# Seeding the output sums of a selective scan with u*D from ScalarE instead of a TensorE matmul

## The chip, the cores and the metric

The kernel runs on one core of a Trainium2 chip. The metric is the device time of one launch in microseconds (us), from the first to the last instruction of the core and what lies around them. A core has five engines with a queue each: TensorE (PE; the loads of its weights are shown as PEld), VectorE (DVE), ScalarE (ACT), GpSimd (POOL) and SyncE (SP, which here only starts transfers). Each works off its own queue in order, and they wait for each other by semaphores.

## The reference, cut to what matters

A batch of 128 sequences of 128 tokens with 192 channels goes through three selective-scan mixers, then gated attention, banded attention and an MLP, in float32. The mixers take most of the time. One of them does this for its 384 inner channels and 16 states (`u` is the convolved and activated input):

```
deltaA = jnp.exp(delta[..., None] * A)
dBu = delta[..., None] * Bm[:, :, None, :] * u[..., None]
_, h = jax.lax.associative_scan(comb, (deltaA, dBu), axis=1)     # h[t] = deltaA[t]*h[t-1] + dBu[t]
y = jnp.einsum('bldn,bln->bld', h, Cm)
return y + u * D                                                 # then: y * silu(res) @ out_proj_w
```

The change touches the last line alone: how `u * D` gets into the sum over the 16 states.

## The kernel before, in words

The batch is cut into 16 rounds. A round has two sets of four sequences, so 4 x 128 = 512 columns, and three mixers for each set: six **groups**, numbered k = 0 to 5 (set k % 2, mixer k // 2). Channels lie on partitions, in three blocks of 128 (m = 0, 1, 2). A group is 48 **beats**: beat x works on state n = x // 3 and block m = x % 3. All engines run the same list of beats in software pipeline; what a beat means on each of them is written out by hand:

- ACT, two beats ahead, makes the decay exp(delta*A) of a beat into one of two PSUM banks dA (`decays`, L866). It may fill a bank only when the scan two beats earlier has read it.
- POOL, three beats ahead, makes the scan's input w*B into `state` (`make_input`, L719), and two beats behind multiplies the scanned state by C for blocks 1 and 2 (`weigh`, L727).
- DVE does the scan of the beat (L1084) and the multiplication by C for block 0 (L1094).
- PE, three beats behind, adds the weighed state to the sum of its block by a matmul with the identity (`scan_sums`, L432). There is one PSUM bank of sums for each block, `y_sum[m]`.

Around this loop lie, at fixed beats, the work that ends the group before (`post`) and that which prepares the group after (`before`). `post`: at beats 2, 3, 4 DVE multiplies the three finished sums into `gate` (L1108), which frees the banks (semaphore `y_free`). At beats 5 and 6 PE does the out projection in two halves (L443), each of which DVE adds to the residual at beats 6 and 8 (L1098). `before`: at beats 8 and 9 DVE takes the statistics for the next normalisation (L1124, L1128), at beat 10 POOL adds to the variance (L732, L735), and ACT, POOL, PE follow with root, Newton step, normalised x, its transposition (L400) and the in projection (L406). At beat 22 ACT makes `u` for the group after.

A third stream is the **tail** of a set: attention and MLP of the round before, spread over the six groups. In group 1 it is the last scores of the banded attention (PE L560 and L487, ACT L974, DVE L1176, PE L502), in group 3 that attention's projections of queries and keys (PE L406 with q_w and k_w, ACT L848). In the first round the first five groups have no tail. Within a beat each engine does its parts in a fixed order: ACT first the decays, then `before`, then the tail; PE first `post`, then `before`, the tail, and `scan_sums` last.

What PE makes for `post`, `before` and the tail goes through two PSUM banks called `side`, in turn: a fill waits until the fill two places earlier was read (`free`).

`u*D` is added by PE as the first matmul of each sum: `skips` holds nine 128x128 matrices with D on their diagonal (made once by POOL at the start, L817), and at x = 0, 1, 2 of a group `scan_sums` waits for `y_free` and runs

```
pe.matmul(y_sum[m][:, :], skips[:, l * MB + m, :], u[:, m, :], start=True, stop=False)      # L427
```

before the first state of that block. A float32 matmul is two records in the trace, one behind the other.

## Time and profile before

| | |
|---|---|
| median of 3 runs | 12291.17 us (12290.74 to 12330.18) |
| the profiled execution | 12300.72 us, of which the span of the instructions is 12299.0 us |
| PE busy | 10450.2 us, 85% of the span |
| POOL busy | 9888.6 us, 80% |
| DVE busy | 9174.5 us, 75% |
| ACT busy | 7041.9 us, 57% |
| granted TensorE clock, mean | 0.91 of full |

The busy shares are means over stages with different limits: none of the engines is full all the time, and in each stage another one is. So they don't tell what 0.3 ms of PE work less is worth; that has to be read where the work stands, from the instructions ahead of it and behind it. PE's busy time counts the whole of each matmul, though one starts before the one ahead has ended; the distance from start to start is what a matmul costs PE.

In rows of a timeline stand the start and the duration in us, the instruction, and in brackets how long its engine had been idle before it and who ended that. In rows of a stretch stand its start and end, its length, the busy time of PE, PEld, DVE, ACT and POOL (with the number of instructions), the granted clock, and the DMA engines' share and GB/s.

### The profile page before, as it was taken

The numbers are of one execution on the slowest core, as the hardware profiler recorded it, in microseconds if no ns is written. First come the engines' busy times: TensorE is split into PE (matmuls) and PEld (weight loads), VectorE is DVE, ScalarE is ACT, GpSimd is POOL, SyncE is SP. The second block draws the span as 40 slices with busy tenths as digits, with TensorE's granted clock in tenths as the row PEclk, the third lists the DMA queues.
The fourth block names the chain that finished last, engine by engine and source line by source line (L and its number), as shares of the span: only waits on it lengthen the run. The fifth ranks groups of instructions, "written<-read, shape, count | busy, mean of one in ns | idle before, by whom it ended". The sixth has DMA issues, their size and how long they took to land. (4 is left out here: it accounts for less than half of the span.)

```text
span 12299.0 us, 153766 instructions
## 1 busy us (share of the span) xinstructions
PE 10450.2 (85%) x33580; PEld 5462.0 (44%) x33612; DVE 9174.5 (75%) x12055; ACT 7041.9 (57%) x12653; POOL 9888.6 (80%) x9217
## 2 busy tenths in 40 slices
PE   5788888888888888888888888888888888888887
PEld 2344444444444444444444444444444444444446
DVE  6777877777777777777778777777777777777771
ACT  4555565655656555555555655556565555555553
POOL 7987887878888888887888878788887888878870
PEclk8899999999999999999999999999999999999996
DMA  3222222222222222222222222222222222222220
GB/s 81 78 73 67 74 72 68 73 68 75 72 69 73 67 73 71 70 74 65 75 69 73 72 68 72 68 75 71 70 72 69 73 72 69 74 66 74 69 67 3
DMA packets 493070, 855.83 MB, mean 70 GB/s; under 512 B 71002, under 2 KB 92224, under 8 KB 492000
## 3 DMA queue, kind: packets, MB, share of 16 engines
q1 hardware_dynamic: 485472, 830.98, 22.1%
q0 software_dynamic: 6528, 13.38, 0.6%
q8 instruction: 330, 5.41, 0.2%
q14 instruction: 740, 6.06, 0.2%
HBM read 825.20 MB, written 18.94 MB: 69 GB/s over the span
## 5 line engine op out<-in xcount | busy, mean ns | idle before, releaser
L719 POOL TENSOR_TENSOR state<-w,bw 128x512 f32<-128x512 f32 x4611 | 5804.2, 1272 | 116.8 <-PE y_sum L432 81.9
L432 PE MATMUL y_sum<-state,ident 128*128 128x512 f32 x9216 | 5047.7, 655 | 299.8 <-POOL state L727 250.6
L727 POOL TENSOR_TENSOR state<-state,cw 128x512 f32<-128x512 f32 x3072 | 3908.9, 1272 | 1432.7 <-DVE state L1084 1429.5
L866 ACT ACTIVATE dA<-delta,decay 128x512 f32<-128x512 f32 x4610 | 3171.0, 690 | 2951.4 <-DVE state L1084 1743.4
L1084 DVE TENSOR_TENSOR_SCAN state<-dA,state 128x512 f32<-128x512 f32 x3072 | 3656.1, 1211 | 548.1 <-ACT dA L866 529.7
L432 PEld LDWEIGHTS y_sum<-state,ident 128*128 128x128 f32 x9216 | 1705.9, 206 | 1844.4 <-issue 1235.1
L1084 DVE TENSOR_TENSOR_SCAN dA<-dA,state 128x512 f32<-128x512 f32 x1536 | 1866.1, 1215 | 244.4 <-ACT dA L866 216.7
L406 PE MATMUL side<-xT,in_w 96*128 96x512 f32 x2328 | 1227.7, 653 | 220.8 <-DVE u L1149 131.0
L1094 DVE TENSOR_TENSOR state<-dA,cw 128x512 f32<-128x512 f32 x1536 | 1062.5, 692 | 160.7 <-DVE dA L1084 0.5
L1176 DVE TENSOR_REDUCE least<-side 128x4 f32<-128x512 f32 x480 | 330.0, 688 | 915.5 <-PE side L560 860.9
L1149 DVE SCALAR_TENSOR_TENSOR u<-side,conv_w,u 128x508 f32<-128x508 f32 (+2 forms) x873 | 647.5, 742 | 415.3 <-ACT u L924 394.4
L406 PEld LDWEIGHTS side<-xT,in_w 96*128 96x128 f32 x2328 | 466.3, 209 | 927.5 <-issue 618.0
L502 PEld LDWEIGHTS outputs<-vv,probsT 128*128 128x128 f32 x3840 | 549.9, 212 | 325.7 <-issue 218.6
L560 PEld LDWEIGHTS side<-qk 32*128 32x128 f32 x3072 | 419.4, 208 | 388.1 <-issue 316.5
L560 PE MATMUL side<-qk 32*128 32x128 f32 x3072 | 495.2, 306 | 105.5 <-DVE u L1149 52.2
L974 ACT ACTIVATE probs<-side,least 128x128 f32<-128x128 f32 x1920 | 542.9, 367 | 51.0 <-DVE least L1176 50.8
L502 PE MATMUL outputs<-vv,probsT 128*128 128x17 f32 (+1 forms) x3840 | 543.7, 278 | 32.3 <-ACT probsT L848 29.4
L400 PE MATMUL side<-ident,mixed 128*96 128x128 f32 x1280 | 227.7, 309 | 324.1 <-ACT mixed L898 299.2
L400 PE MATMUL side<-ident,w 128*96 128x128 f32 x776 | 169.4, 360 | 329.3 <-ACT w L896 174.2
L487 PEld LDWEIGHTS side<-ident,probs 128*128 128x128 f32 x1920 | 267.1, 161 | 374.7 <-issue 237.4
L443 PEld LDWEIGHTS side<-out_w,gate 128*128 128x128 f32 x2304 | 382.4, 190 | 103.3 <-issue 86.0
L462 PE MATMUL side<-u,x_w 128*44 128x512 f32 x582 | 305.9, 668 | 134.8 <-ACT u L935 134.8
(160 smaller groups left out, 11354.9 us busy)
## 6 DMA issues: line engine op xcount, KB each, us to landing
bw<-bc_dram SPq DMA_DIRECT2D x1539, 256.0 KB, 3.2
cw<-bc_dram SPq DMA_DIRECT2D x1537, 256.0 KB, 3.1
out_dram<-ht SPq DMA_DIRECT2D x32, 384.0 KB, 2.8
bc_dram<-x_dbl SPq DMA_DIRECT2D x97, 64.0 KB, 1.6
fetched<-in_emb_dram,rows_now POOLq DMA_INDIRECT x136, 3.5
in_w<-in_in_w_dram SPq DMA_DIRECT2D x1, 1152.0 KB
in_w<-in_in_w_dram SPq DMA_DIRECT2D x1, 576.0 KB
out_w<-in_out_w_dram SPq DMA_DIRECT2D x1, 576.0 KB
```

Of the source, the lines that this page charges most:

```text
L400: ins = pe.transpose(tile[0:KC, b * T:(b + 1) * T], src[:, b, k * KC:(k + 1) * KC], ident[:, :])
L406: ins = pe.matmul(tile[0:m, :], weight(k), src[0:KC, k, :], start=k == 0, stop=k == CH - 1)
L432: pe.matmul(y_sum[m][:, :], ident[:, :], state[n % HRS][:, m, :], start=False, stop=n == NS - 1).then_inc(summed, 1)
L502: ins = pe.matmul(outputs[:, at * width:(at + 1) * width], probsT[(t0 + a) % 2][:, b, :], vv[:, b, a * width:(a + 1) * width], start=True, ...
L560: ins = pe.matmul(tile[:, at], qk[rows_, g, at], qk[rows_, HGS + g, at], start=True, stop=True)
L719: pool.tensor_tensor(state[n % HRS][:, m, :], w[s][:, m, :], bw[row % ROWS][:, :], ALU.mult).then_inc(in_ready, 1)
L727: pool.tensor_tensor(state[n % HRS][:, m, :], state[n % HRS][:, m, :], cw[row % ROWS][:, :], ALU.mult).then_inc(weighed, 1)
L866: act.activation(decays_bank(k, ("scan", x))[:, :], delta[s][:, m, :], ACT.Exp, scale=decay[:, l, m, n:n + 1]).then_inc(exp_ready, 1)
L974: ins = act.activation(probs[(t0 + a) % 2][:, b, :], tile[:, b * P:(b + 1) * P], ACT.Exp, bias=least[:, (t0 + a) % UNITS, b:b + 1], scale= ...
L1084: dve.tensor_tensor_scan(out=tile[:, :] if m < DW else to, data0=tile[:, :], data1=to, initial=0.0, op0=ALU.mult, op1=ALU.add).then_inc(sc ...
L1094: dve.tensor_tensor(state[n % HRS][:, m, :], tile[:, :], cw[row % ROWS][:, :], ALU.mult).then_inc(first_weighed, 1)
L1149: ins = dve.scalar_tensor_tensor(out=acc[:, :, lag:T], in0=x[:, :, 0:T - lag], scalar=conv_w[:, l, m, 3 - lag:4 - lag], in1=acc[:, :, lag: ...
```

## The change

ACT writes u*D into the banks of the sums, with D as the per-partition scale of a copy (`seed`), at beats 2, 3 and 4 behind that beat's decays. It waits there for `u_ready` and for `y_free` of its block. PE's L427 is gone; the first state of a block waits for `seeded` and is added, like all others, without the flag that starts a sum anew. So that the banks add from the first, PE fills each of them once at the start of the program by a matmul of the identity with 512 columns of out_w, and ACT waits for that (`sums_open`). `skips` and POOL's L817 are gone. What ACT waits for before it overwrites `u` (at beat 16) is now its own `seeded`.

```diff
-        skips = sb("skips", [P, L * MB, P])
@@ scan_sums, PE
                 n, m = divmod(x, MB)
-                if n == 0:
-                    pe.wait_ge(y_free, upto(i, SLOTS * MB, (k - 1) * MB + m + 1))
-                    pe.matmul(y_sum[m][:, :], skips[:, l * MB + m, :], u[:, m, :], start=True, stop=False)
                 if m < DW:
                     pe.wait_ge(first_weighed, upto(i, SLOTS * NS * DW, (k * NS + n) * DW + m + 1))
                 else:
                     pe.wait_ge(weighed, upto(i, SLOTS * NS * PW, (k * NS + n) * PW + m - DW + 1))
-                pe.matmul(y_sum[m][:, :], ident[:, :], state[n % HRS][:, m, :], start=False, stop=n == NS - 1
-                          ).then_inc(summed, 1)
+                if x == first_sum[m]:
+                    pe.wait_ge(seeded, upto(i, SLOTS * MB, k * MB + m + 1))
+                pe.matmul(y_sum[m][:, :], ident[:, :], state[n % HRS][:, m, :], start=False, stop=n == NS - 1,
+                          skip_group_check=True).then_inc(summed, 1)
@@ start of PE
             pe.wait_ge(set_up, 1)
-            pe.wait_ge(diag_set, 1)
+            pe.wait_ge(loaded, LOADED)
             pe.wait_ge(consts, 2)
+
+            for d in range(MB):
+                ins = pe.matmul(y_sum[d][:, :], ident[:, :], out_w[:, :, :, :].rearrange("p l m c -> p (l m c)")[:, 0:N],
+                                start=True, stop=True)
+            ins.then_inc(sums_open, 1)
@@ start of POOL
-            pool.wait_ge(loaded, LOADED)
-            pool.affine_select(out=skips[:, :, :], in_=skip[:, :].unsqueeze(2).broadcast_to([P, L * MB, P]),
-                               compare_op=ALU.is_equal, fill=0.0, base=0, pattern=[[0, L * MB], [-1, P]],
-                               channel_multiplier=1).then_inc(diag_set, 1)
@@ ACT
+            def seed(k, m):
+                _, s, l = group_of(k)
+                act.wait_ge(u_ready, upto(i, SLOTS, k + 1))
+                act.wait_ge(y_free, upto(i, SLOTS * MB, (k - 1) * MB + m + 1))
+                act.activation(y_sum[m][:, :], u[:, m, :], ACT.Copy, scale=skip[:, l * MB + m:l * MB + m + 1]).then_inc(seeded, 1)
@@ before, ACT, beat 16
                     if m == 0:
-                        act.wait_ge(summed, upto(i, SLOTS * BEATS, (k - 1) * BEATS + MB))
+                        act.wait_ge(seeded, upto(i, SLOTS * MB, k * MB))
@@ the loop over beats, ACT
                             decays(k_, x)
+                        if part != "last" and k >= 0 and beat in SEED:
+                            seed(k, SEED.index(beat))
                         if part != "last":
                             before(k, beat)
@@ start of ACT
             act.preload_act_table_set(EXP_SET)
+            act.wait_ge(sums_open, 1)
```

`SEED = (2, 3, 4)` and `first_sum = range(MB)`, so block m is seeded at beat 2 + m and first added to at x = m.

## Rows read from the trace of the kernel before

**Rows 1.** Groups of instructions by line and shape: count | busy us, mean ns | idle before.

```profile
L427 PE MATMUL y_sum<-u,skips 128*128 128x512 f32 x576 | 304.7, 611 | 19.5 <-DVE gate L1108 19.5
L866 ACT ACTIVATE dA<-delta,decay 128x512 f32<-128x512 f32 x4610 | 3171.0, 690 | 2951.4 <-DVE state L1084 1743.4 <-DVE state L1094 1195.2
L875 ACT ACTIVATE dA<-spare 128x512 f32<-128x512 f32 x291 | 174.3, 599 | 138.6 <-DVE state L1084 138.0
L924 ACT ACTIVATE u<-side,conv_b,conv_w 128x512 f32<-128x512 f32 x291 | 225.3, 774 | 297.8 <-PE side L406 295.5
```

**Rows 2.** Beats 0 to 15 of groups 1, 2, 3, 5: length, busy us by engine, clock.

```profile
6120.20:6153.90 33.70, 31.28 (x145) 20.19 (x145) 29.58 (x42) 19.34 (x43) 30.15 (x31) 0.97 0.24 69
6235.80:6270.50 34.70, 32.05 (x119) 17.98 (x118) 29.73 (x53) 17.94 (x36) 33.06 (x40) 1.00 0.31 90
6358.20:6401.30 43.10, 38.83 (x129) 22.20 (x130) 28.48 (x38) 21.05 (x41) 35.28 (x35) 0.94 0.21 62
6618.10:6651.30 33.20, 21.66 (x63) 10.96 (x64) 28.59 (x45) 13.73 (x24) 32.49 (x35) 0.93 0.27 80
```

**Rows 3.** Timeline of POOL, beat 10 of groups 1, 2 and 3 (start, duration).

```profile
6144.87 0.20 POOL L732 TENSOR_TENSOR step<-mean_var 128x4 f32<-128x4 f32 x1 [2.92 <-DVE mean_var L1128]
...
6260.54 0.20 POOL L732 TENSOR_TENSOR step<-mean_var 128x4 f32<-128x4 f32 x1
...
6389.59 0.23 POOL L735 TENSOR_SCALAR var<-mean_var 128x4 f32<-128x4 f32 x1 [4.72 <-DVE mean_var L1128]
```

**Rows 4.** Timeline of PE, start of group 3.

```profile
6359.84 1.08 PE L400 MATMUL side<-ident,mixed 128*96 128x128 f32 x4 [7.46 <-ACT mixed L898]
6360.72 1.91 PE L432 MATMUL y_sum<-state,ident 128*128 128x512 f32 x2
...
6373.79 1.02 PE L427 MATMUL y_sum<-u,skips 128*128 128x512 f32 x2
6374.65 1.02 PE L432 MATMUL y_sum<-state,ident 128*128 128x512 f32 x2
...
6382.61 2.11 PE L443 MATMUL side<-out_w,gate 128*128 128x192 f32 x12
```

**Rows 5.** Timeline of DVE, beats 4 to 9 of groups 1, 2 and 3.

```profile
6130.01 0.67 DVE L1108 TENSOR_TENSOR gate<-y_sum,gate 128x512 f32<-128x512 f32 x1
...
6140.17 0.56 DVE L1098 TENSOR_TENSOR h<-h,side 128x384 f32<-128x384 f32 x1 [0.93 <-PE side L443]
...
6259.24 0.25 DVE L1128 BATCH_NORM_AGGREGATE mean_var<-stats 128x2 f32<-128x6 f32 x2
...
6384.76 0.55 DVE L1098 TENSOR_TENSOR h<-h,side 128x384 f32<-128x384 f32 x1 [2.59 <-PE side L443]
```

**Rows 6.** Timeline of PE, beats 5 and 6 of group 1.

```profile
6133.07 2.11 PE L443 MATMUL side<-out_w,gate 128*128 128x192 f32 x12
...
6136.20 1.13 PE L427 MATMUL y_sum<-u,skips 128*128 128x512 f32 x2
6137.16 1.02 PE L432 MATMUL y_sum<-state,ident 128*128 128x512 f32 x2
6138.02 2.11 PE L443 MATMUL side<-out_w,gate 128*128 128x192 f32 x12
```

**Rows 7.** Timeline of ACT, beat 4 of group 1 and beat 5 of group 3.

```profile
6130.12 0.69 ACT L866 ACTIVATE dA<-delta,decay 128x512 f32<-128x512 f32 x1 [1.63 <-DVE state L1084]
6130.75 1.12 ACT L974 ACTIVATE probs<-side,least 128x128 f32<-128x128 f32 x4
...
6374.13 0.69 ACT L866 ACTIVATE dA<-delta,decay 128x512 f32<-128x512 f32 x1 [1.45 <-DVE state L1084]
```

**Rows 8.** Timeline of ACT, start of the program.

```profile
46.05 1.28 ACT L1052 ACT_TABLE_LOAD   x1 [2.58 <-DVE decay L1337]
49.01 0.20 ACT L890 ACTIVATE log_var<-var 128x4 f32<-128x4 f32 x1 [1.68 <-POOL var L735]
```

**Rows 9.** The first half of group 2's stretch, columns as in Rows 2.

```profile
6235.80:6252.50 16.70, 14.05 (x43) 6.89 (x42) 16.08 (x25) 8.71 (x16) 15.98 (x20) 1.00 0.38 119
```

More of the change, by code:

```diff
@@ L30 @@
 Y = (2, 3, 4)
+SEED = (2, 3, 4)
 OUT = (5, 6)
@@ L227, in tower @@
         cw_loaded = [sem(f"cw_loaded{x}") for x in range(ROWS)]
-        consts, consts_dve, log_a_capped, log_a, set_up, diag_set, rows_ready, rows_picked = map(
-            sem, ("consts", "consts_dve", "log_a_capped", "log_a", "set_up", "diag_set", "rows_ready", "rows_picked"))
+        consts, consts_dve, log_a_capped, log_a, set_up, sums_open, rows_ready, rows_picked = map(
+            sem, ("consts", "consts_dve", "log_a_capped", "log_a", "set_up", "sums_open", "rows_ready", "rows_picked"))
         gate_pool, gate_dve, gate_sp = map(sem, ("gate_pool", "gate_dve", "gate_sp"))
@@ L238, in tower @@
             sem, ("stat_ready", "var_ready", "root_ready", "rstd_ready", "xn_ready"))
-        tap_ready, u_ready, gate_ready, soft_ready, w_ready, delta_set = map(
-            sem, ("tap_ready", "u_ready", "gate_ready", "soft_ready", "w_ready", "delta_set"))
+        seeded, tap_ready, u_ready, gate_ready, soft_ready, w_ready, delta_set = map(
+            sem, ("seeded", "tap_ready", "u_ready", "gate_ready", "soft_ready", "w_ready", "delta_set"))
         t_stat, t_var, t_root, t_rstd, t_xn = map(sem, ("t_stat", "t_var", "t_root", "t_rstd", "t_xn"))
@@ L337, in behind @@
             return (k, beat - lag) if beat >= lag else (k - 1, beat - lag + BEATS)
+        first_sum = range(MB)
         turns = []
```

## The prediction, made before the result

> **What bounds the kernel now.** I looked at the groups of instructions by line first, for what the removed and the added work cost [rows 1]; then at the six groups of one round by stretches, since the page shows no engine full on average [rows 2]; then, engine by engine, at the timeline of the beats that the change touches. The reader is to see three things.
>
> First, PE loses 288 float32 matmuls, the 576 records of L427 [rows 1]. They stand at beats 3, 4 and 5 of each of the 96 groups, ahead of and between the two halves of the out projection L443. So only the stretch from a group's first beat to its statistics at beats 8 and 9 can gain directly.
>
> Second, what ends that stretch is POOL's step at beat 10, since all that follows (root, normalised x, in projection, convolution, next u) hangs on it, and POOL's inputs for the scans queue behind it. In groups 1 and 3 POOL stands there and waits for DVE's statistics, 2.92 and 4.72 us [rows 3]. In group 2 it comes to that step with no wait at all, and in groups 2 and 5 it is busy 33.06 of 34.70 and 32.49 of 33.20 us [rows 2, 3]; the same stretches of groups 0 and 4 look like these. There POOL's own 1.27 us instructions set the pace, and neither PE nor DVE can shorten it.
>
> Third, where POOL waits, it is PE that is late. In group 3 PE sits idle 7.46 us for the tail's normalised x and then runs without a gap to the second L443; DVE waits 2.59 us for that half [rows 4, 5]. In group 1 DVE waits 0.93 us for it [rows 5].
>
> **What goes, by group.** What an L427 costs PE is its distance to the next start: 6374.65 - 6373.79 = 0.86 us at full clock [rows 4]. Three are 2.58 us a group, 288 are 248 us, and that would be the gain if PE were the bound everywhere.
>
> *Group 3.* All three stand in the unbroken stretch between L400 and the second L443 [rows 4]. Without them that L443 starts at 6382.61 - 2.58 = 6380.03 and DVE's addition moves from 6384.76 to 6382.2, with it the statistics and POOL's L735. POOL waited 4.72 us, so 2.1 us of its wait are left and all 2.58 us arrive. The seeds should be there in time: DVE frees the banks at beats 2 to 4 and PE, three beats behind, first adds at beats 3 to 5, so each seed has about a beat, and ACT waits for others at just this point [rows 7]. ACT's reads of queries and keys out of `side` end a fill's time before they are asked for, so these banks don't bind. Gain 2.58 us.
>
> *Group 1.* Here another wait comes up. The first L443 fills the `side` bank from which ACT's L974 of beat 4 reads the scores, and L974 ends at 6130.75 + 1.12 = 6131.87, 1.20 us before L443 starts [rows 6, 7]. L974 now stands behind the third seed in ACT's queue. That seed waits for y_free, which comes at 6130.01 + 0.67 = 6130.68 [rows 5], when ACT is still in the decay of 6130.12 to 6130.81 [rows 7]; so the wait itself costs nothing, but the seed's 0.6 to 0.8 us push L974 to an end at about 6132.6. PE, two L427 ahead, would be ready for L443 at 6133.07 - 1.72 = 6131.35 and now waits for L974: the first half gains 6133.07 - 6132.6 = about 0.45 instead of 1.72 us. Behind it the third L427 goes too: 6137.16 - 6136.20 = 0.96 us [rows 6]. Second half and statistics: 0.45 + 0.96 = 1.4 us earlier, which POOL's 2.92 us of wait let through. Bounds: with a seed of 0.60 us it is 1.55, of 0.77 us 1.35.
>
> *Groups 0, 2, 4, 5.* Zero, because POOL hides it [rows 2]. If PE were late there for once, the most that could come is 0.86 us for each L427 behind which it had been late.
>
> *The first round* has no tail beside its first five groups, so PE has no full stretch there; counted as zero. 15 rounds are left: 15 x (2.58 + 1.4) = 59.7 us.
>
> **What is added.** *The seeds*: 288 activations of 128x512 from SBUF into PSUM with a scale that is a tile. The trace has no copy like this; the nearest are 599 ns (L875: to PSUM, scale a number) and 774 ns (L924: two operands that are tiles) [rows 1]. I take 690 ns, that of L866, which has the same kinds of operand and the same destination [rows 1]: 199 us more for ACT, busy 13.73 to 21.05 us of stretches of 33 to 43 us [rows 2]. Behind a seed in ACT's queue stands the decay of the next beat, for which DVE waits. Its cover is ACT's own wait for DVE: the decay of beat 5 in group 3 came after 1.45 us of idleness [rows 7]. A seed waits for DVE's L1108, which follows the scan that also releases that beat's decay, so decay and L1108 run side by side (0.69 and 0.67 us) and the seed starts as the decay ends, while DVE is in its next scan of 1.2 us. Where the tail gives ACT nothing at beats 2 to 4 (groups 0, 4, 5) the seed is done before the next bank dA is free: zero. Gone cover would cost 0.69 us for each seed.
>
> *PE's new wait*: the first states of a block wait for `seeded`; behind them stand the out projection and the tail. Before, PE waited for y_free and then spent 0.86 us in L427; now it waits for y_free plus a seed of 0.69 us, hand-over included about the same. Where PE is right on DVE's heels, as in group 2, nothing is gained or lost.
>
> *The start*: ACT waits for three opening matmuls. PE can begin them when the set-up ends, 46.05 [rows 8]. At half clock such a pair lasts 1.91 us, as in the first L432 after the idle time [rows 4], with starts some 1.7 us apart: 2 x 1.7 + 1.9 = 5.3, so they end at about 51.4, and ACT's L890 goes from 49.01 [rows 8] to 51.4: 2.4 us later, once, on a serial path. POOL's L817 lay beside the set-up and saves nothing. No transfer is added or moved, nor passes anything on SP's or POOL's queue.
>
> *The clock.* In group 2's stretch PE is busy 14.05 of 16.70 us, and the granted clock is full, 1.00 [rows 9]; in group 5, where it is busy 21.66 of 33.20 us, the mean is still 0.93 [rows 2]. So I price the loss of 2.58 us of matmul a group at nothing. The Trainium skill, "TensorE: Matmul & The Clock Gate", HAM oscillation, speaks against that: activity releases the throttle, and a PE that rests between its bursts finds itself at half rate in the next one. By it the sum would be smaller, as in the rival on the clock below.
>
> **Sum.** 59.7 - 2.4 = 57.3 us. The profiled execution took 12300.72 us; less 57.3 it is 12243.4. The median of the runs shown is 12291.17, 9.55 us under it, so I forecast 12291.17 - 57.3 = 12233.9, in round figures 12234 us, 0.47% faster. Less or more than 0.5% (61 us) is about what a measurement of this kernel can tell from no change; the forecast lies just on the near side.
>
> **Rivals.**
>
> *PE was the bound in more places than I count.* Group 1 then gains its full 2.58 us (if L974 isn't what L443 waits for) and group 2 some 0.86: 15 x 6.0 - 2.4 = 88 us, 12203 us. For: DVE waits for L443 in groups 1 and 3 [rows 5], and the first-half stretch of group 2 is nearly as full of PE work [rows 9]. Against: POOL comes to beat 10 without a wait in group 2 [rows 3].
>
> *Hidden anyway.* What the stretch gains is given back at the next wait that another engine sets, and only the start is left, or the part of group 3: 12250 to 12294, about 12275. For: POOL's margin in group 1 is only 1.5 us after the gain [rows 3]. Against: all engines are late by the same amount behind beat 10, so the lead should travel on.
>
> *The clock falls.* Place: group 2, beats 4 to 7, where PE already rests and now rests more. At half clock the two L443 of 2.11 us each cost 4.2 us more. The third L427 gives back 0.86, and DVE's statistics end at 6259.24 + 0.25 = 6259.49, 1.05 us before POOL asks for them [rows 3, 5]. So 4.2 - 0.86 - 1.05 = 2.3 us a round are lost: 12234 + 15 x 2.3 = 12269. For: the pair at 1.91 us after 7.46 us of rest [rows 4]. Against: the full clock in this very stretch [rows 9]. The rule behind it is that of the Trainium skill's page cited above.
>
> *Slower: ACT becomes what DVE waits for.* Place: beats 2 to 6 of every group. If the seeds don't fit into ACT's waits, the next decays, and DVE's scans with them, come later by the seed. One seed of three on the path is 96 x 0.69 = 66 us, two 132, three 199. It turns the gain into a loss from 57.3 / 96 = 0.6 us a group on, so with one seed it is even; with two it is 12234 + 132 = 12366, 0.6% slower. For: it is an in-order queue with two banks of decays only. Against: idle times of 1.63 and 1.45 us ahead of decays at just these beats [rows 7].
>
> **How the numbers follow.** Forecast 0.47 (its own range 12215 to 12255), PE the bound in more places 0.20, hidden 0.15, clock 0.10, ACT 0.08. Faster by over 0.5% is under 12229.7: all of the second case and a third of the first, 0.36. Slower by over 0.5%: the ACT case with two seeds or more and a little for what I don't see, 0.10. The rest, 0.54, is no change that can be told. The range takes in the first four cases whole and a little beyond the second: 12185 to 12300.
>
> **What would show it.** Right: DVE's L1098 at beat 8 of group 3 waits about as long as before or less and POOL's wait at L735 falls from 4.72 to some 2.1 us; in group 1 POOL's wait falls from 2.92 to some 1.5 us, and the first L443 starts right behind L974; groups 0, 2, 4, 5 keep their lengths to 0.3 us; seeds last about 0.69 us; PE's busy time falls by some 250 to 300 us. Wrong: group lengths that grow; idle time of DVE for decays at beats 4 to 7; L974 not at the first L443's start; a granted clock under 1.0 in the first half of group 2.

## The result, and the profile after

The changed kernel takes 12181.12 us, the median of 4 runs (12176.7 to 12184.3), against 12300.3 us (12290.74 to 12330.18) for the kernel before, of which one run more is counted here than in the table ahead of the prediction: ratio 0.9899, 95% interval 0.988 to 0.9917. It is 119 us faster where 57 were forecast, and just outside the range (12185 to 12300). The profiled execution took 12176.70 us (span 12174.9), with a mean granted clock of 0.917 instead of 0.910. The busy line of its page:

```profile
PE 10120.2 (83%) x33042; PEld 5283.5 (43%) x33042; DVE 9171.8 (75%) x12055; ACT 7224.2 (59%) x12941; POOL 9878.7 (81%) x9216
```

PE is busy 330 us less, ACT 182 us more, DVE and POOL as before.

The lines of the changed kernel are some higher than before: decays L869 (was L866), scan L1096, sums L434 (L432), out projection L445 (L443), exps of the scores L983 (L974), DVE's L1110 (L1098), POOL's variance L739 and L742 (L732 and L735). The seeds are L896.

What was forecast step by step is there. First the groups by line of the changed kernel (count | busy us, mean ns | idle before), which answer to [rows 1]: a seed lasts 689 ns, that of a decay, as assumed, and PE waits 108 us in all for seeds.

```profile
L434 PE MATMUL y_sum<-state,ident 128*128 128x512 f32 x9216 | 5000.2, 650 | 427.5 <-POOL state L734 278.5 <-ACT y_sum L896 108.1 <-issue 24.9
L869 ACT ACTIVATE dA<-delta,decay 128x512 f32<-128x512 f32 x4610 | 3171.5, 690 | 2722.7 <-DVE state L1096 1591.5 <-DVE state L1106 1113.7 <-issue 2.4
L896 ACT ACTIVATE y_sum<-u,skip 128x512 f32<-128x512 f32 x288 | 198.6, 689 | 15.7 <-DVE gate L1120 15.7
```

The timeline of PE at the start of group 3 answers to [rows 4]. The rest of 7.46 us is the same, the stretch behind it is as full, and the matmuls by `skips` are gone from it. The second L445 starts 20.32 us after L403, where it was 22.77: 2.45 us earlier.

```profile
6300.90 1.08 PE L403 MATMUL side<-ident,mixed 128*96 128x128 f32 x4 [7.46 <-ACT mixed L907]
...
6314.97 1.88 PE L434 MATMUL y_sum<-state,ident 128*128 128x512 f32 x4
6316.69 2.11 PE L445 MATMUL side<-out_w,gate 128*128 128x192 f32 x12
...
6321.22 2.11 PE L445 MATMUL side<-out_w,gate 128*128 128x192 f32 x12
```

ACT at beat 4 of group 1 answers to [rows 7]: the third seed stands between the decay and the exps L983, which start 1.27 us after the decay instead of 0.63.

```profile
6068.30 0.69 ACT L869 ACTIVATE dA<-delta,decay 128x512 f32<-128x512 f32 x1 [1.02 <-DVE state L1096]
6068.94 0.69 ACT L896 ACTIVATE y_sum<-u,skip 128x512 f32<-128x512 f32 x1
6069.57 1.12 ACT L983 ACTIVATE probs<-side,least 128x128 f32<-128x128 f32 x4
```

PE at the same place (compare [rows 6]) now waits for those exps, as the forecast said it would:

```profile
6070.84 2.19 PE L445 MATMUL side<-out_w,gate 128*128 128x192 f32 x12 [1.15 <-ACT probs L983]
...
6075.00 2.11 PE L445 MATMUL side<-out_w,gate 128*128 128x192 f32 x12
```

POOL at beat 10 of groups 1, 2 and 3 answers to [rows 3]: the waits are 1.74, none and 2.38 us instead of 2.92, none and 4.72.

```profile
6081.86 0.20 POOL L739 TENSOR_TENSOR step<-mean_var 128x4 f32<-128x4 f32 x1 [1.74 <-DVE mean_var L1140]
...
6197.98 0.20 POOL L739 TENSOR_TENSOR step<-mean_var 128x4 f32<-128x4 f32 x1
...
6328.20 0.23 POOL L742 TENSOR_SCALAR var<-mean_var 128x4 f32<-128x4 f32 x1 [2.38 <-DVE mean_var L1140]
```

ACT at the start (compare [rows 8]) goes on at 51.37 instead of 49.01 us, behind the three opening matmuls:

```profile
51.37 0.20 ACT L899 ACTIVATE log_var<-var 128x4 f32<-128x4 f32 x1 [4.27 <-PE y_sum L623]
```

In what follows, "earlier at beat 9" means that the scan of beat 9 starts so much sooner after the group's first scan; "half clock" is a granted TensorE clock of 1.2 GHz, "full clock" one of 2.4 GHz. These steps make 2.43 us a round in group 3 and 1.19 in group 1 by beat 9 (medians over 13 rounds), so 15 x 3.62 - 2.3 = 52 us. The other 67 us come from elsewhere. Some 9 of them are group 4's, which is 0.59 us earlier at beat 9 and still 0.61 at its end. Most of the rest comes after beat 9, from stretches in which the change touches nothing, above all in group 3, which ends 9.25 us earlier. Group 3 of one round in five stretches (beats 0 to 8, 9 to 15, 16 to 23, 24 to 31, 32 to 47; columns as in [rows 2], the clock third from the end, behind POOL), the kernel before:

```profile
6358.24:6386.45 28.21, 26.61 (x79) 14.69 (x80) 16.40 (x23) 12.18 (x21) 26.57 (x22) 0.91 0.26 78
6386.45:6401.33 14.88, 12.25 (x51) 7.51 (x51) 12.07 (x17) 8.86 (x20) 8.70 (x13) 0.99 0.12 30
6401.33:6431.78 30.45, 26.12 (x95) 14.70 (x93) 19.07 (x24) 14.42 (x30) 21.80 (x19) 0.84 0.20 69
6431.78:6462.84 31.06, 27.01 (x90) 13.16 (x90) 15.95 (x20) 22.20 (x41) 19.09 (x16) 0.89 0.18 54
6462.84:6500.06 37.22, 34.81 (x136) 20.82 (x134) 30.31 (x37) 23.17 (x51) 28.70 (x24) 0.82 0.22 67
```

and the changed kernel:

```profile
6299.29:6325.05 25.76, 24.15 (x73) 13.63 (x74) 16.41 (x22) 14.23 (x24) 25.76 (x22) 0.89 0.32 82
6325.05:6339.93 14.88, 12.25 (x51) 7.72 (x51) 12.08 (x17) 8.63 (x19) 9.46 (x14) 0.97 0.11 36
6339.93:6367.02 27.09, 22.93 (x96) 12.72 (x95) 18.99 (x23) 14.47 (x29) 21.74 (x19) 0.95 0.26 78
6367.02:6395.78 28.76, 24.07 (x91) 11.72 (x91) 15.95 (x19) 22.17 (x42) 19.13 (x16) 1.00 0.19 58
6395.78:6431.83 36.05, 31.29 (x135) 18.59 (x134) 30.30 (x36) 23.09 (x51) 28.69 (x24) 0.91 0.23 69
```

The first stretch is 2.45 us shorter, the second exactly as long, and the last three, with the same instructions and the same busy time of DVE, ACT and POOL, are 3.36, 2.30 and 1.17 us shorter. What differs there is the granted clock, 0.84, 0.89, 0.82 against 0.95, 1.00, 0.91, and with it PE's busy time. One place close up, beats 29 and 30, PE of the kernel before:

```profile
6455.53 1.91 PE L467 MATMUL side<-x_dbl,dt_w 12*128 12x512 f32 x2 [1.47 <-ACT probs L974]
6457.37 1.12 PE L487 MATMUL side<-ident,probs 128*128 128x128 f32 x4
6458.28 1.91 PE L432 MATMUL y_sum<-state,ident 128*128 128x512 f32 x2
6460.12 2.07 PE L560 MATMUL side<-qk 32*128 32x128 f32 x8
```

and of the changed kernel:

```profile
6390.83 1.12 PE L469 MATMUL side<-x_dbl,dt_w 12*128 12x512 f32 x2 [1.47 <-ACT probs L983]
6391.88 0.66 PE L489 MATMUL side<-ident,probs 128*128 128x128 f32 x4
6392.38 1.02 PE L434 MATMUL y_sum<-state,ident 128*128 128x512 f32 x2
6393.98 1.15 PE L562 MATMUL side<-qk 32*128 32x128 f32 x8 [0.58 <-ACT spare L955]
```

The same rest of 1.47 us ahead of the same matmul, and the work behind it once at 1.2 GHz (1.91 us for a pair), once at 2.4 GHz (1.02 to 1.12).

It goes the other way too. Group 2 in two rounds of the one trace of the changed kernel:

```profile
6173.25:6299.30 126.05, 103.84 (x316) 51.90 (x314) 101.01 (x153) 70.52 (x128) 99.88 (x99) 0.91 0.24 71
...
6914.45:7036.75 122.30, 100.56 (x316) 49.97 (x314) 101.11 (x153) 70.51 (x128) 99.74 (x99) 0.94 0.24 73
```

One program, one execution, 3.75 us apart by the clock. In the kernel before the group takes 122.4 to 122.5 us in 14 of these 15 rounds and 126.3 in one.

### The profile page after: what moved, and what is told of

Read it like the earlier page. It is cut to its first block and busy times, and to the rows that moved or that the text cites. A ratio compares the mean times of both kernels' runs of the same rounds, so it can differ in the third digit from the quotient of the medians.

```text
span 12174.9 us, 153265 instructions
## 1 busy us (share of the span) xinstructions
PE 10120.2 (83%) x33042; PEld 5283.5 (43%) x33042; DVE 9171.8 (75%) x12055; ACT 7224.2 (59%) x12941; POOL 9878.7 (81%) x9216
## 5 line engine op out<-in xcount | busy, mean ns | idle before, releaser
L434 PE MATMUL y_sum<-state,ident 128*128 128x512 f32 x9216 | 5000.2, 650 | 427.5 <-POOL state L734 278.5
L869 ACT ACTIVATE dA<-delta,decay 128x512 f32<-128x512 f32 x4610 | 3171.5, 690 | 2722.7 <-DVE state L1096 1591.5
L1096 DVE TENSOR_TENSOR_SCAN state<-dA,state 128x512 f32<-128x512 f32 x3072 | 3658.5, 1211 | 587.7 <-ACT dA L869 557.8
L434 PEld LDWEIGHTS y_sum<-state,ident 128*128 128x128 f32 x9216 | 1682.3, 205 | 1933.3 <-issue 1155.2
L1096 DVE TENSOR_TENSOR_SCAN dA<-dA,state 128x512 f32<-128x512 f32 x1536 | 1866.1, 1215 | 238.0 <-ACT dA L869 204.1
L562 PE MATMUL side<-qk 32*128 32x128 f32 x3072 | 460.4, 291 | 140.2 <-ACT probs L983 55.6
L983 ACT ACTIVATE probs<-side,least 128x128 f32<-128x128 f32 x1920 | 543.0, 367 | 51.0 <-DVE least L1188 50.8
L562 PEld LDWEIGHTS side<-qk 32*128 32x128 f32 x3072 | 388.3, 194 | 403.9 <-issue 329.1
L403 PE MATMUL side<-ident,mixed 128*96 128x128 f32 x1280 | 234.9, 316 | 350.8 <-ACT mixed L907 330.7
L445 PEld LDWEIGHTS side<-out_w,gate 128*128 128x128 f32 x2304 | 379.7, 190 | 137.2 <-issue 103.2
L445 PE MATMUL side<-out_w,gate 128*128 128x192 f32 x2304 | 411.6, 329 | 26.4 <-ACT probs L983 17.2
```

The source lines that it names most:

```text
L434: pe.matmul(y_sum[m][:, :], ident[:, :], state[n % HRS][:, m, :], start=False, stop=n == NS - 1, skip_group_check=True).then_inc(summed, 1)
L445: ins = pe.matmul(tile[:, (b % 2) * C:(b % 2 + 1) * C], gate[s][:, m, b * T:(b + 1) * T], out_w[:, l, m, :], start=m == 0, stop=m == MB - 1)
L562: ins = pe.matmul(tile[:, at], qk[rows_, g, at], qk[rows_, HGS + g, at], start=True, stop=True)
L869: act.activation(decays_bank(k, ("scan", x))[:, :], delta[s][:, m, :], ACT.Exp, scale=decay[:, l, m, n:n + 1]).then_inc(exp_ready, 1)
L983: ins = act.activation(probs[(t0 + a) % 2][:, b, :], tile[:, b * P:(b + 1) * P], ACT.Exp, bias=least[:, (t0 + a) % UNITS, b:b + 1], scale= ...
L1096: dve.tensor_tensor_scan(out=tile[:, :] if m < DW else to, data0=tile[:, :], data1=to, initial=0.0, op0=ALU.mult, op1=ALU.add).then_inc(sc ...
```

## The experiments

Theory A: the steps of the forecast are worth what they show at beat 9; the rest is which of TensorE's rests are followed by half clock, and that shifts with anything that moves the work. Theory B: the removed matmuls free TensorE in more places than I counted, and the clock plays no part. The table has the runs; the ratio is to the kernel before run beside it, a group's length is from its first scan to the next group's (median of 13 rounds of the trace), a round's the mean, "clock" the mean grant of the profiled run. "Fillers" are added matmuls of no use, explained where they first come in.

| kernel | median us (lowest to highest) | ratio, 95% interval | groups 0 to 5 | round | clock |
|---|---|---|---|---|---|
| before | 12300.3 | 1 | 129.6 115.6 122.5 141.8 118.1 119.9 | 747.5 | 0.910 |
| changed | 12181.1 | 0.9899 (0.988 to 0.9917) | 130.0 114.9 126.0 132.6 117.5 119.7 | 739.9 | 0.917 |
| no u*D | 12095.6 (12094 to 12098) | 0.9836 (0.9823 to 0.9849) | 129.7 112.2 122.2 132.3 117.4 119.9 | 733.9 | 0.920 |
| before + seeds to a spare tile | 12328.2 (12290 to 12359) | 1.0032 (1.002 to 1.0044) | as before | 747.5 | 0.911 |
| seeds in group 3 only | 12270.8 (12236 to 12319) | 0.9982 (0.9968 to 0.9995) | 134.6 ... 132.4 ... | 740 to 761 | 0.907 |
| before + 4 places filled | 12238.4 (12238 to 12250) | 0.9954 (0.9941 to 0.9967) | 129.6 115.6 122.3 138.8 118.0 119.9 | 744.9 | 0.920 |
| before + 77 fillers | 12066.1 (12053 to 12076) | 0.9805 (0.9788 to 0.9822) | 126.5 112.6 121.0 136.3 115.6 120.3 | 731.6 | 0.960 |
| changed + 77 fillers | 12027.4 (12011 to 12045) | 0.9774 (0.9756 to 0.9792) | 128.2 111.2 120.4 133.8 116.4 120.3 | 729.9 | 0.952 |
| seeds late | 12095.8 (12095 to 12098) | 0.983 (0.9814 to 0.9846) | 129.9 112.3 122.2 132.3 117.4 119.8 | 733.9 | 0.922 |
| seeds late + 77 fillers | 12022.4 (12017 to 12028) | 0.9772 (0.9756 to 0.9788) | 128.1 111.9 120.3 135.3 116.4 120.2 | 729.4 | 0.951 |
| before + idle POOL op | 12300.9 (12292 to 12310) | 1.0001 (0.9992 to 1.001) | as before | 748.8 | 0.909 |
| changed + idle POOL op | 12097.3 (12097 to 12131) | 0.9842 (0.9828 to 0.9855) | 129.9 114.9 119.8 132.1 117.4 119.8 | 733.9 | 0.920 |
| seeds late + 107 fillers | 11800.2 (11798 to 11803) | 0.9594 (0.958 to 0.9607) | 122.5 110.6 117.4 127.2 115.5 119.9 | 714.5 | 0.978 |
| before + 104 fillers | 11957.3 (11946 to 11968) | 0.9703 (0.9682 to 0.9724) | 126.1 112.4 120.7 129.8 115.6 119.9 | 724.7 | 0.973 |
| changed + 107 fillers | 11843.0 (11835 to 11855) | 0.961 (0.9589 to 0.9631) | 122.4 111.2 118.5 127.2 115.5 119.8 | 717.6 | 0.975 |
| before + 102 fillers | 11931.6 (11920 to 11943) | 0.9695 (0.9677 to 0.9713) | 125.0 112.4 120.7 129.8 115.6 120.0 | 723.5 | 0.971 |
| changed + same 102 fillers | 11852.6 (11839 to 11858) | 0.9628 (0.9611 to 0.9644) | 124.8 111.2 118.5 127.2 115.5 119.8 | 718.6 | 0.972 |

**No u*D at all.** From the changed kernel, the seeds and the term of the output that they carry are left out:

```
-    act.activation(y_sum[m][:, :], u[:, m, :], ACT.Copy, scale=skip[...]).then_inc(seeded, 1)
+    pe.matmul(y_sum[m][:, :], ident[:, :], state[n % HRS][:, m, :], start=n == 0, ...)
```

> Leaves u*D out of the sums: no matmul by the diagonals and no seed; the first state of a block waits for y_free as the diagonal matmul did. Theory A (two parts: the freed PE time itself, and which of PE's rests are followed by half clock): by beat 9 group 3 is shorter by about 2.5 us and group 1 by about 2.5 us too (1.2 in the changed kernel), since no seed stands ahead of the softmax L974; the rest of the round goes with the granted clock and isn't given by the work removed, so the time is 12150 to 12250 us. Theory B (the gain is the PE work removed, all of it, and the seeds on ScalarE cost some back): clearly faster than the changed kernel, by 15 x 1.3 us or more, under 12160 us.

Measured 12095.58 us. The steps at beat 9 are 1.83 us in group 1 and 2.57 in group 3, 4.4 a round; the round is 13.6 shorter. So the time was A's miss and B's hit, and A's 2.5 us for group 1 were 1.83, but beat 9 accounts for a third of the gain.

**The seeds alone.** The kernel before with its matmuls; ACT makes u*D as well, into a tile that nobody reads.

```
+    act.activation(idle[:, :], u[:, m, :], ACT.Copy, scale=skip[...]).then_inc(seeded, 1)
```

> Keeps the matmul by the diagonals and lets ScalarE make u*D as well, at the same beats behind the same waits, into a tile that nobody reads. Theory A: no direct cost and no gain; L974 of group 1 ends at about the start of the first L443 as that stands with the matmuls in place, groups keep the lengths of the kernel before to 0.3 us, time 12285 to 12315 us. Rival (ScalarE's own shift moves the round): group lengths differ by over 0.5 us somewhere and the time leaves 12285 to 12315 us. If seeds cost what they last: 66 to 199 us more.

In the profiled execution (12290.22 us) every group has its length of before to 0.1 us: 288 activations more on ACT cost nothing there. The median, 12328.2, is outside the 12285 to 12315 us that A gave. The other runs reach 12359 us and were not profiled; their granted clock is 0.905 to 0.908 where the profiled one has 0.911, and where they lost it is open.

**Seeds in group 3 only.**

```
+SEEDED = (3,)
-    if n == 0:
+    if n == 0 and k not in SEEDED:      # matmul by skips as before
```

> Seeds on ScalarE in group 3 alone, the matmul by the diagonals kept in the other five groups. Theory A: group 3 is 2.4 us shorter at beat 9; behind that its granted clock decides, so group 3 ends between 131 and 140 us (141.8 before, 132.6 changed) and the time is 12180 to 12260 us. Theory B (gain in proportion to the PE work removed): a sixth of the matmuls goes, so about a sixth of the 120 us: 12270 to 12285 us.

Group 3 is 2.55 us earlier at beat 9 and ends 9.4 us earlier, as in the changed kernel, yet the round goes from 740.5 to 761.2 us in turn: groups 0 and 1, whose code is that of before, are up to 5 and 11 us longer. A step of 2.5 us in one group shifts the others by more than itself, either way. The time, 12270.8 us, is in B's range and not in A's (12180 to 12260); the groups don't bear B out, since group 3 gains 9.4 us a round in the profiled execution and the others lose it all again (that execution is the slowest of the 12, 12318.9 us), but A's number missed too.

**More work for TensorE.** The kernel before with matmuls whose weights are zero, into a bank of sums that is open, at four of its rests in group 3:

```
+    for cols in FILL.get((k, beat, place), ()):
+        pe.matmul(y_sum[...][:, 0:cols], zeros[:, :], out_w[...][:, 0:cols], start=False, stop=False)
```

> The kernel before with MORE PE work: in group 3, where PE rests at beats 17, 18, 23 and 29 (1.4, 2.4, 1.7 and 1.5 us), matmuls with weights of zero into an open bank of sums, 0.86, 1.7, 1.3 and 1.3 us long, ahead of the instruction that waits. All matmuls by the diagonals stay. Theory A (half clock behind these rests is what the changed kernel escapes in group 3): the time at half clock in group 3 falls from 37.5 us a round to under 25, group 3 from 141.8 to 134 to 138 us, the time to 12190 to 12250 us. Theory B (less PE work is what makes it faster): no gain, 12290 to 12340 us.

Faster, with more work and not one instruction less: group 3 takes 138.78 us instead of 141.82, at a clock of 0.92 instead of 0.87 (a stretch of the filled kernel, columns as above). The time is in A's range; the group is not (134 to 138 us).

```profile
6332.87:6471.65 138.78, 125.70 (x460) 70.23 (x460) 93.73 (x113) 80.65 (x161) 104.86 (x92) 0.92 0.21 64
```

**Fillers at 38 rests of the round**, in both kernels:

> The kernel before, with 77 more matmuls a round (weights of zero, 59.8 us of TensorE work a round at full clock) put into 38 of TensorE's rests of 1 us and more, each about 0.8 of the rest that it stands in. Theory A (a large part of the time hangs on which rests are followed by half clock): although TensorE gets some 900 us more work over the 15 rounds, the kernel is faster than before: the half-clock time of 119.5 us a round falls under 80, rounds fall from 747.5 to between 725 and 742, time 11950 to 12220. Theory B (the clock does not matter; TensorE's work counts where TensorE is late): the fillers stand in rests, so they are free at best and cost at worst: rounds 747.5 or more, time 12290 to 12500.

> The changed kernel with the same fillers in the same rests. Theory A: with the rests filled in both kernels, the clock's part of the gain goes and the steps that were forecast are left: 2.4 us a round in group 3 and 1.2 in group 1, less the 2.3 at the start, so it is 30 to 75 us faster than the kernel before with the same fillers, not 119; half clock under 80 us a round. Theory B: the gain is in the removed matmuls alone, so the distance to the filled kernel before stays 119 us (100 to 140).

The kernel before gets 230 us faster by 900 us of added matmuls; B is out. With fillers in both, the distance is 12066.09 - 12027.39 = 38.7 us, in the range that A gave. But the clock isn't level yet (0.960 and 0.952), and group by group the two differ by 1.7 us one way and up to 2.5 the other, so this number alone shows little.

**Seeds last in their beats**, behind `before` and the tail:

```
                         if part != "last" and k >= 0 and beat in SEED:
                             seed(k, SEED.index(beat))
                         # moved from behind decays() to the end of the beat
```

> The changed kernel with the seeds issued last in their beats, behind what ScalarE has to do there for the tail. In group 1 the exps of the tail no longer stand behind a seed, so TensorE's out projection no longer waits 1.14 us for them: both theories expect group 1 to be 0.8 to 2 us earlier at beat 9 than in the changed kernel. Theory A: what the round does is then the clock's to say: it differs from the 739.9 us by anything between -8 and +7, so 12070 to 12290, and not by the same amount as beat 9. Theory B: the round is shorter by what beat 9 is, 0.8 to 2 us, so 12150 to 12170.

> The changed kernel with the seeds last in their beats and the same fillers. Theory A: the two savings add where the clock is not in play: 10 to 30 us under the changed kernel with fillers, and the fastest of these kernels that compute everything. Theory B: slower than the changed kernel, by what the fillers cost, 0 to 200 us.

At beat 9 group 1 gains 0.65 us, less than either theory's 0.8, so 10 us in all; the time falls by 85. Most of it is group 2, 122.2 us in 14 of 15 rounds instead of 126.0 in most, and the later beats of group 1, which ends 2.66 us earlier. The time and the round are those of the kernel without u*D (12095.6 us, 733.9): seeds that stand last in their beats cost nothing here. With the 77 fillers the same move is worth 5 us (12027 to 12022, ranges that overlap), less than the 10 to 30 that A gave, and with the long set below 43. So its worth hangs on what stands around it, which is A's sign, though A's own numbers were either too wide to test it (12070 to 12290) or missed.

**A delay that delays nothing.** At beat 10 of group 3, in POOL's wait, a product of zeros in a spare tile:

```
     pool.wait_ge(stat_ready, ...)
+    if part == "loop" and k == 4:
+        pool.wait_ge(idled, i)
+        pool.tensor_tensor(idle[:, :], idle[:, :], idle[:, :], ALU.mult).then_inc(idled, 1)
```

> The kernel before with one more POOL instruction a round (a product of zeros in a spare tile, about 1.0 us by the two sizes 128x4 at 0.20 and 128x512 at 1.27 us), at beat 10 of group 3 between POOL's wait of 4.72 us for the statistics and the line that everything later in the group hangs on. It is a delay and nothing else. Theory A (what comes after beat 10 falls otherwise against the stretches at half clock): the round doesn't get longer by 1.0. In the changed kernel the same work stands 2.4 us earlier and lost 6.8 us more by the end of the group; if the place against the half-clock stretches decides, a shift the other way changes the group as well: group 3 ends 136 to 138 instead of 142.8, the rounds fall from 747.5 to 740 to 745, the time to 12180 to 12260. Theory B (no clock): group 3 is 1.0 longer at its end, rounds 748.5, time 12305 (12295 to 12315).

> The changed kernel with the same kind of POOL instruction at the same place, about 2.4 us long, so that the work after beat 10 of group 3 stands where it stood in the kernel before, with none of the matmuls by the diagonals. Theory A: the delay of 2.4 costs more than 2.4, since the half-clock stretches of the kernel before come back behind it: group 3 ends 139 to 142 instead of 132.6 (7 to 9.5 us longer), rounds 744 to 750, time 12240 to 12330. Theory B: group 3 is 2.4 longer, rounds 742.3, time 12217 (12205 to 12230).

Both theories were wrong on what the instruction does, since neither saw the cover: POOL waits a second time, 2.40 us for ACT's root, and takes the delay out of that. POOL in the changed kernel with the instruction:

```profile
6289.44 1.95 POOL L766 TENSOR_TENSOR idle<-idle 128x1060 f32<-128x1060 f32 x1 [2.12 <-DVE mean_var L1145]
...
6295.87 0.20 POOL L747 TENSOR_TENSOR step<-var,root 128x4 f32<-128x4 f32 x1 [0.48 <-ACT root L905]
```

The wait for the root is 0.48 instead of 2.41 us, and group 3 goes on as without it (to 0.15 us at beat 16). In the kernel before (0.82 us) the time stays, 12300.9, which is B's range and not A's. In the changed kernel it falls by 84 us all the same, outside both ranges, and most of it in group 2, five groups later. Beats 0 to 19, 20 to 31 and 32 to 47 there, the changed kernel:

```profile
6173.25:6226.65 53.40, 46.07 (x157) 23.49 (x156) 46.42 (x80) 27.38 (x51) 49.83 (x52) 1.00 0.29 87
6226.65:6265.00 38.35, 33.72 (x89) 14.63 (x88) 24.21 (x32) 25.66 (x45) 24.59 (x20) 0.82 0.19 57
6265.00:6299.29 34.29, 24.05 (x73) 13.78 (x71) 30.38 (x43) 17.47 (x33) 25.45 (x28) 0.88 0.21 62
```

and with the idle instruction:

```profile
6141.02:6193.36 52.34, 46.06 (x157) 23.47 (x156) 45.55 (x79) 27.38 (x51) 49.90 (x52) 1.00 0.28 89
6193.36:6226.56 33.20, 29.31 (x93) 12.94 (x92) 24.01 (x33) 24.24 (x43) 22.81 (x19) 0.95 0.22 66
6226.56:6260.78 34.22, 23.26 (x69) 12.65 (x67) 30.47 (x44) 18.89 (x35) 27.13 (x29) 0.88 0.21 62
```

The first stretch is 1.06 us shorter at full clock in both, so that part isn't the clock's. It is one instruction of the tail on DVE, on 128x12 values, at beat 17. The changed kernel:

```profile
6218.23 1.25 POOL L734 TENSOR_TENSOR state<-state,cw 128x512 f32<-128x512 f32 x1
6218.31 1.21 DVE L1251 TENSOR_SCALAR small_sb<-small_sb 128x12 f32<-128x12 f32 x1
```

and with the idle instruction:

```profile
6186.06 0.17 DVE L1256 TENSOR_SCALAR small_sb<-small_sb 128x12 f32<-128x12 f32 x1
6186.16 1.26 POOL L735 TENSOR_TENSOR state<-state,cw 128x512 f32<-128x512 f32 x1
```

Where POOL's product starts 0.08 us ahead of it, DVE's instruction lasts until that product has ended; where it is 0.10 us ahead of POOL's, it takes 0.17 us. POOL stands 0.19 us later in the group here, enough to turn the order round in every round; why it does is not shown. The middle stretch, 38.35 us at a clock of 0.82 or 33.20 at 0.95, is the clock's part, and the larger one. So an edit that adds work and takes none away is worth 0.7%, about 15 of the 84 us through the order of two instructions and most of the rest through the clock. What picks the one clock pattern or the other in a given build, the traces don't show: in the changed kernel itself the rounds of 126.0 and of 122.3 us have the same 1.2 us on DVE.

**The long set of fillers**, 107 matmuls a round at 54 rests:

> The seeds last in their beats, with the fillers of the run before it and 28 more places or longer fillers at the rests of 0.8 us and more that its trace still shows (another 13 to 14 us of matmuls a round at full clock). Theory A: half clock falls from 48.6 to under 30 us a round, rounds from 729.4 to 715 to 727, time 11820 to 11990. Against it: from here on the fillers themselves delay TensorE where a rest is shorter than what is put in, and the time is 12022 or more.

(The text undercounts its additions: they are 30 matmuls, 24 us a round at full clock.) Measured 11800.24 us, under the range that A gave, and the fastest of all: 4.1% under the kernel before, 3.1% under the changed one. The busy line of its page: POOL's work is what it was, and PE is at 92%, 107 fillers included.

```profile
PE 10811.6 (92%) x36252; PEld 5577.0 (47%) x36252; DVE 9164.9 (78%) x12055; ACT 7216.0 (61%) x12941; POOL 9888.3 (84%) x9217
```

**The direct part, at a level clock.**

> The kernel before (matmuls by the diagonals kept) with the long set of fillers, 104 matmuls a round: those of the fastest kernel so far but for the three that stand in waits for a seed, which this kernel hasn't. With TensorE near full clock all round there is hardly a half-clock stretch left to choose between. Theory A: half clock under 20 us a round, time 11815 to 11880, so that the way u*D is added is worth 20 to 60 us when the clock is level. Theory B (the removed matmuls are worth 119 us by themselves): 11910 to 11930.

> The changed kernel (seeds first in their beats) with the long set of fillers, 107 matmuls a round. Theory A: under the filled kernel before by 20 to 60 us; over the one with the seeds last in their beats (11800) by what group 1's beat 9 is, 0.65 us a round, so 5 to 15 us: 11805 to 11815. Theory B: under the filled kernel before by 100 to 140 us.

114 us apart, B's number, and A's missed. A's single times missed too: 11957 where 11815 to 11880 were given, and 11843 where 11805 to 11815 were. That the seeds' place is worth 43 us here (11843 to 11800) is only in part the 0.64 us a round at beat 9 of group 1; half clock differs as well, 12.1 against 6.8 us a round, and the rest was not worked out. But the set was measured out on the changed kernel, whose rest at beat 9 of group 0 is 6.7 us; that of the kernel before is 4.3, and six microseconds of fillers make its group 0 1.9 us later. So the pair was run again with the same 102 fillers in both, none longer than its rest there:

> The kernel before with 102 fillers a round: the last set without the two at beat 9 of group 0 that are longer than this kernel's rest there (the changed kernel's is 6.7 us, this one's 4.3; the trace of the last filled kernel before shows the rest gone and group 0 1.9 us later). Theory A: 1.9 us a round less than the last one, so 11957 - 28 = 11929 (11910 to 11945). Theory B, by which the kernel before can't get nearer to the changed one than 119 us: 11957.

> The changed kernel with the same 102 fillers, none of them in a wait for a seed. Theory A: what is left between the two at a level clock is what the seeds take away in group 1 (1.2 us), in group 2 (about 1.1) and in group 3 (2.6), 4.9 us a round, 73 us (55 to 90) under the filled kernel before. Theory B: 100 to 140 us under it. That the forecast's two groups alone count (1.2 and 2.6): 57 us, less the start, 55.

Theory A holds on both: 11931.57 us (11929 expected) and 79.0 us between the two (73 expected, 55 to 90), and B's 100 to 140 are out. Groups 1 and 3 of the kernel before with these fillers:

```profile
5937.80:6050.27 112.47, 107.99 (x371) 58.03 (x371) 92.03 (x116) 74.14 (x127) 101.40 (x95) 0.98 0.24 75
6170.92:6300.70 129.78, 122.06 (x475) 67.15 (x474) 93.71 (x114) 80.44 (x161) 103.25 (x91) 1.00 0.22 66
```

and of the changed kernel with them:

```profile
5902.84:6014.11 111.27, 105.65 (x365) 56.80 (x365) 92.03 (x116) 76.02 (x130) 101.39 (x95) 0.98 0.24 76
6135.50:6262.70 127.20, 119.48 (x469) 65.99 (x468) 93.71 (x113) 82.47 (x164) 103.28 (x91) 1.00 0.22 68
```

At one clock in both they differ by 1.20 and 2.58 us. Over 13 rounds the medians are 1.21 and 2.58 at beat 9 and, to 0.1 us, at the end of the group, so 15 x 3.79 - 2.3 = 54.6 us, the forecast's 57.3 less the 0.2 us that group 1 fell short by. The mean rounds differ by 4.86 us (723.47 and 718.61); what is over 3.79 stands mostly in group 2. There the clock still differs behind beat 28 (half clock for 5.8 and 2.9 us a round), but it isn't the clock alone. In rounds whose group 2 has no half clock at all, it takes 118.5 us in the kernel before (one round), and in the changed one 118.5 us in 8 rounds, where DVE's instruction of beat 17 lasts 1.3 us, and 117.4 in 3, where it lasts 0.17. So group 2 keeps 1.1 us of the removed matmuls when that instruction comes in ahead of POOL's, and nothing when it doesn't. What is left of the 79 us, some 8, is less than the spread of these runs.

## Why the prediction was wrong, step by step

- *Group 3, 2.58 us a round.* Right: 2.43 in the changed kernel, 2.58 with the fillers.
- *Group 1, 1.4 us.* Right in its mechanism, the exps behind the seed; 1.19 to 1.21 us measured, under the bounds of 1.35 to 1.55. The first half gained 0.41 us (0.45 forecast); the second brought 0.79 instead of 0.96: it starts 4.16 us after the first, where it was 4.95.
- *Groups 0, 2, 4, 5, nothing.* Right for groups 0 and 5, not quite for the other two. At beat 9 groups 2, 4 and 5 are 0.6 to 0.9 us earlier. With the fillers in both these leads are given back by beat 20 to 0.1 us in the median round, but group 2 keeps 1.1 us in the rounds in which DVE's instruction of beat 17 doesn't run into POOL's. Without fillers group 4 keeps its 0.6 us, 9 us in all.
- *Seeds, decays, the start.* Right: 689 ns; no loss for the decays, which the profiled execution with seeds into a spare tile shows by itself; 2.36 us at the start against 2.4. The rival "ACT becomes what DVE waits for" is out, and so is "hidden anyway".
- *The clock: "I price the loss of 2.58 us of matmul a group at nothing".* This is the step that failed. The shares quoted for it were those of beats 0 to 15 of two groups, and the clock of the later beats, 0.82 to 0.89 in group 3, did not enter it. They bore most of the 67 us that the steps leave over, with another sign than the rival on the clock gave: group 3 alone gains 6.8 us a round behind beat 9, and group 2 loses some 4 in most rounds. That rival took the mechanism to be a fall in the beats that lose their matmuls; there the clock stays where it was, 1.00 [rows 9] and 1.00 in group 2's first 20 beats. What changed is the clock behind rests that no edit touches. The rule of the Trainium skill, "TensorE: Matmul & The Clock Gate", HAM oscillation, that a PE resting between bursts runs the next one at half rate, fits the fillers, with which the clock of the kernel before goes from 0.910 to 0.971. What the prediction drew from it, that less work of PE would make the clock fall, did not come: it rose from 0.910 to 0.917.
- *"PE was the bound in more places"* (12203 us) came nearest in its time, and mostly by luck: group 1 gains 1.2 us and not its 2.58, and with the fillers in both only groups 1 and 3 keep in every round what they gain at beat 9. Its 0.86 us for group 2 is there at beat 9 and is kept in some rounds only.

So 52 to 55 of the 119 us are the forecast's steps, some 9 are group 4's lead, and most of the rest is the clock's.

## What to carry to other kernels

Where TensorE's clock is under full, an edit's worth can't be read from one timing: look at the granted clock of the stretches behind the edit too, and compare both versions with the same fillers at TensorE's rests, each filler shorter than the rest in either kernel. Then leave the fillers in: 107 of them took the changed kernel from 12181 to 11843 us, more than the whole change did. An edit that moves instructions without saving any may be worth over half a per cent here, and that is no evidence for its idea.

## What the runs showed of the hardware that I had not expected

- Work of no use makes the kernel faster: 900 us of matmuls by zero weights raise PE's busy time by only 432 us (10450.2 to 10881.9), since the others run at the higher clock, and take 230 us off the time (the 900 is an estimate, 59.8 us a round from 0.86 us for 512 columns).
- The same rest of 1.47 us ahead of the same matmul is followed by half clock in one kernel and by full clock in another, and in one execution a group takes 126.0 or 122.3 us in different rounds. So a rest by itself doesn't tell what follows it. The Trainium skill, "TensorE: Matmul & The Clock Gate", Part 1, "What's actually happening", says that the stretch of time in which activity is judged runs free of the program's start, which would fit; no row here shows that.
- An instruction of 1.95 us on POOL that fills an existing wait changed the time by 84 us, most of it in a group that comes five groups later.
- One DVE instruction on 128x12 values lasts 0.17 us or up to 1.34. In all 17 traces it is long only where it starts while a POOL instruction runs, and it mostly ends 0.03 us after that one.
